# Selective scan on eight cores: softplus by one ScalarE table, one product for dt*x, and one more state per step made by GpSimd

### What does this kernel compute?

```python
# x: (16, 128, 64, 64) float32; d_inner 256, 16 states, rank 16, 2 directions, 4096 tokens
h = silu(depthwise3x3(conv1x1(x, fc1)))             # "pre": 256 channels
xi, z = split(conv1x1(h, in_proj)); xi = silu(xi)
x_dbl = einsum(xs, x_proj_w)                        # 16 rows of dt, 16 of B, 16 of C, for each direction
dt = softplus(einsum(dt_rows, dt_proj_w) + dt_proj_b)
A = -exp(A_log)
def step(hs, inp):                                  # over the 4096 tokens, forwards and backwards
    dA = jnp.exp(dt_t[..., None] * A[None])         # "decay"
    hs = hs * dA + (dt_t * x_t)[..., None] * B_t    # "u" is the second term
    y_t = einsum(hs, C_t)                           # "hc" is hs * C_t before its sum over the states
y = y_forwards + y_backwards + skip
out = fc2(layernorm(out_proj(layernorm(y) * silu(z)))) + x     # "post"
```

### What was edited?

- dt: before, ScalarE made |v| and max(v, 0) of the projection v (two instructions for each half, from PSUM), then exp(-|v|) and ln(1 + ...) over both halves, and GpSimd added the two parts, half by half. Now ScalarE's Softplus function makes dt itself. The first half is copied out of PSUM at slot 3, and both halves go through Softplus at slot 5, between two table loads.
- dtx: GpSimd's two products of 512 columns at slots 10 and 11 become one of 1024 at slot 11 (12 in the first step).
- Each list of exchanged states has one more state; the slots are moved.
- In the setup the first two loads of B and C move from ScalarE's queue to SyncE's, and the first step's decay of state 0 comes ahead of the copies of dtx.
- Waits on the positive part become waits on dt. At the end two factors take other buffers.

```diff
-EXCHANGED_EARLY = ((2, 15), (8, 4), (11, 8))
-EXCHANGED = ((4, 0), (6, 3), (8, 5), (11, 8))
-EXCHANGED_POST = ((4, 0), (6, 2), (9, 5))
-EXCHANGED_ALONE = ((4, 0), (6, 3), (8, 5), (11, 8))
-EXCHANGED_POST_ALONE = ((7, 3), (10, 7))
+EXCHANGED_EARLY = ((2, 15), (8, 4), (10, 6), (13, 9))
+EXCHANGED = ((4, 0), (6, 2), (8, 5), (11, 7), (13, 9))
+EXCHANGED_POST = ((4, 0), (6, 2), (9, 5), (12, 8))
+EXCHANGED_ALONE = ((4, 0), (6, 2), (8, 5), (11, 7), (13, 9))
+EXCHANGED_POST_ALONE = ((5, 1), (7, 3), (11, 8))
+DTX_SLOT, FIRST_DTX_SLOT = 11, 12
...
-            def dt_linear(s1, a, bank=pre_bank):
-
-                act.wait_ge(s_dtp, 2 * s1 + a + 1)
-                if a == 0:
-
-                    wait(act, s_dt, HALVES * s1)
-                run(dt_exp[:, a, :], bank[:, :], ACT.Abs, bias=dt_b[:, a:a + 1]).then_inc(s_abs, 1)
-                run(dt_lin[:, a, :], bank[:, :], ACT.Relu, bias=dt_b[:, a:a + 1]).then_inc(s_lin, 1)
-
-            def dt_softplus(s1):
-
-
-                act.wait_ge(s_abs, 2 * s1 + 2)
-                run(dt_exp[:, :, :], dt_exp[:, :, :], ACT.Exp, scale=-1.0).then_inc(s_e, 1)
-                act.wait_ge(s_e, s1 + 1)
-                run(dt_exp[:, :, :], dt_exp[:, :, :], ACT.Ln, bias=1.0).then_inc(s_ln, 1)
+            def copy_first_half(s1):
+
+                act.wait_ge(s_dtp, 2 * s1 + 1)
+                run(dt_lin[:, :], pre_bank[:, :], ACT.Identity, bias=dt_b[:, 0:1]).then_inc(s_lin, 1)
+
+            def softplus_halves(s1):
+
+                act.wait_ge(s_lin, s1)
+                run(dt[s1 % 2][:, 0, :], dt_lin[:, :], ACT.Softplus).then_inc(s_dt, 1)
+                act.wait_ge(s_dtp, 2 * s1 + 2)
+                run(dt[s1 % 2][:, 1, :], pre_bank[:, :], ACT.Softplus, bias=dt_b[:, 1:2]).then_inc(s_dt, 1)
...
+            nc.scalar.preload_act_table_set(SOFTPLUS_SET)
             for a in range(HALVES):
-                dt_linear(0, a, (pre_bank, post_bank)[a])
-            load_bc(0, 0, 0)
-            load_bc(0, 0, 1)
+                act.wait_ge(s_dtp, a + 1)
+                run(dt[0][:, a, :], (pre_bank, post_bank)[a][:, :], ACT.Softplus, bias=dt_b[:, a:a + 1]).then_inc(s_dt, 1)
             nc.scalar.preload_act_table_set(LN_EXP_SET)
-            dt_softplus(0)
+            decays(0, 0)
             for a in (1, 0):
                 fill_dtx(0, a)
-            for n in (0, 1):
-                decays(0, n)
+            decays(0, 1)
...
-                    if n in ((7, 8) if st.first else (3, 4)) and not st.last:
-                        dt_linear(s + 1, n - (7 if st.first else 3))
+                    if n == (7 if st.first else 3) and not st.last:
+                        copy_first_half(s + 1)
...
+                    if n == (9 if st.first else 5) and not st.last:
+                        if st.early is not None:
                             nc.scalar.preload_act_table_set(SILU_SET)
                             silu_hidden(st.early, post_bank)
-                            nc.scalar.preload_act_table_set(LN_EXP_SET)
+                        nc.scalar.preload_act_table_set(SOFTPLUS_SET)
+                        softplus_halves(s + 1)
+                        nc.scalar.preload_act_table_set(LN_EXP_SET)
...
-                if a == 0:
-                    pool.wait_ge(s_ln, s1 + 1)
-                    pool.wait_ge(s_lin, 2 * s1 + 2)
-                G.tensor_tensor(dt[par][:, a, :], dt_exp[:, a, :], dt_lin[:, a, :], ALU.add).then_inc(s_dt, 1)
...
-                pool.wait_ge(s_dt, HALVES * s1 + a + 1)
-                G.tensor_tensor(dtx[:, a, :], dt[par][:, a, :], xi[par][:, a, :], ALU.mult).then_inc(s_dtx, 1)
+            def dt_times_x(s1, par):
+
+                pool.wait_ge(s_xi_in, xi_in_count(s1))
+                if s1 < DIRECT:
+                    pool.wait_ge(s_xia, 2 * s1 + 2)
+                wait(pool, s_fill, HALVES * s1)
+                wait(pool, s_su, swapped_before(STATES * s1))
+                pool.wait_ge(s_dt, HALVES * (s1 + 1))
+                G.tensor_tensor(dtx[:, :, :], dt[par][:, :, :], xi[par][:, :, :], ALU.mult).then_inc(s_dtx, 1)
```

More of the change, by code:

```diff
@@ L105 @@
 SILU_SET = "silu_and_others"
+SOFTPLUS_SET = "softplus"
 class Step:
@@ L301, in build @@
         low_rows = sb("low_rows", [LOW, WIN])
-        dt_lin = sb("dt_lin", [P, HALVES, WIN])
-        dt_exp = sb("dt_exp", [P, HALVES, WIN])
+        dt_lin = sb("dt_lin", [P, WIN])
         skip = sb("skip", [P, HALVES, WIN])
@@ L344, in build @@
         z_banks = [y_bank[:, i * BLOCKS // 2:(i + 1) * BLOCKS // 2, :].rearrange("p j n -> p (j n)") for i in range(2)]
-        gate_w, gate_b = dt_lin, dt_exp
+        gate_w, gate_b = xi[0], skip
         x_end = hidden[:, :, :].rearrange("p a n -> p (a n)")
@@ L412, in build @@
         s_dtp = sem("dt_projected")
[L413 to L416, removed]
+        s_lin = sem("dt_first_half_copied")
         s_dt = sem("dt_ready")
@@ L533, in load_window @@
                 wait(sp, s_xi_st, 16 * (b * PRES + 2 * win + 2))
-                wait(sp, s_dtx, HALVES * (s1 - 1))
+                wait(sp, s_dtx, s1 - 1)
                 wait(sp, s_low, s1)
                 if s1 % WINS == 0:
-                    wait(sp, s_lin, HALVES * s1)
+                    wait(sp, s_dt, HALVES * s1)
                     load_directions_weights(k)
@@ L586, in load_bc @@
                 sp.dma_start(bc_rows[:, at:at + 2, :, :], src).then_inc(s_bc[m % C_PAIRS], 16)
+            sp.wait_ge(s_setup_dve, SETUP_DVE)
+            for m in (0, 1):
+                load_bc(0, m)
             def step(st):
@@ L688, in dt_proj @@
                 else:
-                    pe.wait_ge(s_lin, 2 * s1 + 1)
+                    pe.wait_ge(s_lin, s1)
                 mm(pre_bank[:, :], dt_w[:, a * P:(a + 1) * P], low_rows[0:RANK, :],
@@ L818, in _ @@
             conv_alone(3, z_banks[1])
-            pe.wait_ge(s_lin, 2)
+            pe.wait_ge(s_dt, HALVES)
             xi_alone(2, pre_bank)
@@ L876, in step @@
                         if n == (9 if st.first else 7):
-                            pe.wait_ge(s_lin, 2 * (s + 1) + 2)
+                            pe.wait_ge(s_dt, HALVES * (s + 2))
                             for a in range(HALVES):
@@ L1061, in silu_xi @@
                     wait(act, s_low, q // 2 - 1)
-                    wait(act, s_dtx, HALVES * (q // 2 - 1))
+                    wait(act, s_dtx, q // 2 - 1)
                 silu_in(xi_at(q), bank, 0, s_xia)
@@ L1089, in copy_low @@
                     nc.scalar.dma_start(bc_dram[par, :, c, :], low_rows[rows, :]).then_inc(s_bcst, 16)
[L1091 to L1098, removed]
             def fill_dtx(s1, a):
-                act.wait_ge(s_dtx, HALVES * s1 + a + 1)
+                act.wait_ge(s_dtx, s1 + 1)
                 wait(act, (s_u0, s_u1)[a], plain_before(s1 * STATES))
                 nc.scalar.copy(dtx_bank[a][:, :], dtx[:, a, :]).then_inc(s_fill, 1)
-            def dt_linear(s1, a, bank=pre_bank):
-                act.wait_ge(s_dtp, 2 * s1 + a + 1)
-                if a == 0:
-                    wait(act, s_dt, HALVES * s1)
-                run(dt_exp[:, a, :], bank[:, :], ACT.Abs, bias=dt_b[:, a:a + 1]).then_inc(s_abs, 1)
-                run(dt_lin[:, a, :], bank[:, :], ACT.Relu, bias=dt_b[:, a:a + 1]).then_inc(s_lin, 1)
-            def dt_softplus(s1):
-                act.wait_ge(s_abs, 2 * s1 + 2)
-                run(dt_exp[:, :, :], dt_exp[:, :, :], ACT.Exp, scale=-1.0).then_inc(s_e, 1)
-                act.wait_ge(s_e, s1 + 1)
-                run(dt_exp[:, :, :], dt_exp[:, :, :], ACT.Ln, bias=1.0).then_inc(s_ln, 1)
+            def copy_first_half(s1):
[6 more added lines that the diff above has]
+                run(dt[s1 % 2][:, 1, :], pre_bank[:, :], ACT.Softplus, bias=dt_b[:, 1:2]).then_inc(s_dt, 1)
             def decays(s, n):
@@ L1285, in step @@
                         swapped_decays(s, n + 1)
-                    if st.early is not None:
-                        if n == (9 if st.first else 5):
+                    if n == (9 if st.first else 5) and not st.last:
+                        if st.early is not None:
                             nc.scalar.preload_act_table_set(SILU_SET)
                             silu_hidden(st.early, post_bank)
-                            nc.scalar.preload_act_table_set(LN_EXP_SET)
+                        nc.scalar.preload_act_table_set(SOFTPLUS_SET)
+                        softplus_halves(s + 1)
+                        nc.scalar.preload_act_table_set(LN_EXP_SET)
+                    if st.early is not None:
                         if n == (10 if st.first else 7):
@@ L1300, in step @@
                         total_y(s, st.p1)
-                    if n == (9 if st.first else 5) and not st.last:
-                        dt_softplus(s + 1)
                     if n == 15 and not st.last:
@@ L1354, in _ @@
             act.wait_ge(s_z_in, 16 * end)
+            act.wait_ge(s_skip_y, end)
             for a in range(HALVES):
@@ L1431, in _ @@
```

(15 more changed lines are left out.)

### Where does the old version spend its time?

One profiled execution on the slowest core, in us unless ns is written; L12 is line 12 of the kernel. 1 busy time (PEld: TensorE's weight loads), 2 busy tenths in 40 slices (PEclk: granted clock), 3 DMA queues, 4 the chain that ended last, 5 costly groups with the idle time before them and its releaser, 6 DMA issues.

```text
span 1825.1 us, 22876 instructions; the slowest of 8 cores (1815.3 to 1825.1 us)
## 1 busy us (share of the span) xinstructions
PE 1420.6 (78%) x7034; PEld 1078.3 (59%) x7034; DVE 1726.8 (95%) x1971; ACT 1350.2 (74%) x2513; POOL 1634.5 (90%) x824
## 2 busy tenths in 40 slices
PE   7899988987787788888878877776667677767767
PEld 5687766766565556666556655554445455555556
DVE  1779999999999999999998999999999999999996
ACT  2677888878667888888988776765555677788776
POOL 0388999999999999999999999999999899999995
PEclk9788899998889999998998887786556677777788
DMA  3564555565455555567556555564545555555551
GB/s 97 155 205 167 177 191 178 195 198 196 174 194 202 185 171 189 194 202 192 184 176 211 178 192 198 171 200 166 178 166 177 186 189 166 178 195 183 182 187 51
DMA packets 102253, 327.46 MB, mean 179 GB/s; under 512 B 35798, under 2 KB 53344, under 8 KB 69364
## 3 DMA queue, kind: packets, MB, share of 16 engines
q1 hardware_dynamic: 99124, 321.66, 53.5%
q10 hardware_dynamic: 3008, 4.36, 0.8%
HBM read 302.92 MB, written 23.07 MB: 179 GB/s over the span
## 4 chain that ended last, share of the span: by engine, by line
POOL 32%; issue 27%; DVE 23%; PE 9%; ACT 7%; DMA 2%; DVEq 0%; POOLq 0%; SPq 0%; ACTq 0%
POOL hc L1620 21%; DVE h L1465 16%; DVE u_bank L1458 6%; POOL decay L1607 4%; PE y_bank L646 3%; POOL dt L1592 3%; POOL dtx L1602 2%; ACT decay L1130 2%; PE post_bank L656 2%; ACT gated L1205 1%; ACT u_bank L1150 1%; PE pre_bank L690 1%; DMA h<-in_dw_rep 1%; POOL rstd L1574 1%; DMA bc_rows<-bc_scratch 1%
## 5 line engine op out<-in xcount | busy, mean ns | idle before, releaser
L1620 POOL TENSOR_TENSOR hc<-h,bc_rows 128x1024 f32<-128x1024 f32 x512 | 1202.2, 2363 | 149.2 <-DVE h L1465 120.0
L1465 DVE TENSOR_TENSOR_SCAN h<-decay,carry,u_bank 128x512 f32<-128x512 f32 x726 | 891.6, 1277 | 0.2 <-ACT carry L1144 0.2
L646 PE MATMUL y_bank<-ident,hc 128*128 128x128 f32 x4096 | 659.5, 316 | 277.3 <-POOL hc L1620 241.8
L646 PEld LDWEIGHTS y_bank<-ident,hc 128*128 128x128 f32 x4096 | 552.5, 163 | 450.0 <-POOL hc L1620 346.7
L1130 ACT ACTIVATE decay<-dt,A 128x512 f32<-128x512 f32 x836 | 553.7, 715 | 108.8 <-DVE h L1465 107.4
L1458 DVE TENSOR_TENSOR u_bank<-dtx_bank,bc_rows 128x512 f32<-128x512 f32 x836 | 536.6, 694 | 5.2 <-DMA bc_rows<-bc_scratch 4.2
L1607 POOL TENSOR_TENSOR decay<-dtx,bc_rows 128x1024 f32<-128x1024 f32 x94 | 222.5, 2367 | 10.1 <-DMA bc_rows<-bc_scratch 10.1
L1465 DVE TENSOR_TENSOR_SCAN h<-u_bank,carry,decay 128x512 f32<-128x512 f32 x170 | 208.2, 1272 | 14.8 <-issue 12.8
L1150 ACT ACTIVATE u_bank<-dt,A 128x512 f32<-128x512 f32 x188 | 128.6, 688 | 100.0 <-DVE h L1465 99.6
L656 PE MATMUL post_bank<-x_halo,conv_w 128*128 128x256 f32 x504 | 134.5, 418 | 14.2 <-ACT xi L1044 11.2
L1465 DVE TENSOR_TENSOR_SCAN h<-decay,u_bank 128x512 f32<-128x512 f32 x110 | 127.7, 1203 | 11.8 <-ACT carry L1144 11.8
(11 more groups left out here) (188 smaller groups left out, 1488.0 us busy)
## 6 DMA issues: line engine op xcount, KB each, us to landing
bc_rows<-bc_scratch SPq DMA_DIRECT2D x254, 1024.0 KB, 5.4
xi<-xi_scratch SPq DMA_DIRECT2D x24, 512.0 KB, 7.4
z_in<-z_scratch SPq DMA_DIRECT2D x16, 512.0 KB, 6.1
z_scratch<-z_out SPq DMA_DIRECT2D x29, 256.0 KB, 6.8
xi_scratch<-xi SPq DMA_DIRECT2D x16, 256.0 KB, 6.7
xi_scratch<-xi_out SPq DMA_DIRECT2D x16, 256.0 KB, 6.8
x_in<-in_x SPq DMA_DIRECT2D x15, 256.0 KB, 6.8
out<-result SPq DMA_DIRECT2D x15, 256.0 KB, 2.8
```

Source lines behind the costliest of these rows:

```text
L646: return mm(out, in_, ident[:, :], is_transpose=True, start=start, stop=True, skip_group_check=True)
L1465: V.tensor_tensor_scan(h[:, n % RING, a, way], rows[0], rows[1], 0.0 if st.fresh else carry[:, n, a:a + 1], ALU.mult, ALU.add).then_inc(do ...
L1620: G.tensor_tensor(hc[:, n % RING, :, :], h[:, n % RING, :, :], bc_rows[:, n % C_RING, 1, :].rearrange("p (a n) -> p a n", a=1).broadcast_t ...
```

### How fast was the old version?

| | before |
|---|---|
| measured, median of 3 runs (range) | 1824.24 us (1821.03 to 1825.96) |
| the profiled execution's span, slowest core | 1825.1 us |
| VectorE (DVE) busy | 1726.8 us, 95% |
| GpSimd (POOL) busy | 1634.5 us, 90% |
| TensorE (PE) busy | 1420.6 us, 78% |
| ScalarE (ACT) busy | 1350.2 us, 74% |
| DMA, mean | 179 GB/s |

### What was predicted before the run?

VectorE was taken to bound most of the kernel. Gains of 29 us where it leads, 4 us in nine forward steps and 2 us in setup made 35 at most; less 7, 1824 - 28 = 1796 us, range 1781 to 1812.

### What happened to the run time?

The kernel now needs 2.5% more time.

The kernel became slower: 1869.57 us, the median of 4 runs (1868.13 to 1875.69), against 1825.1 us for the kernel before beside it (4 runs, 1821.03 to 1828.43). The ratio is 1.0246, with a 95% interval of 1.0224 to 1.0268. The prediction was 1796 us, with a range of 1781 to 1812 us.

The account below looks back on a forecast made before the run.

Parts of the forecast that it names:

- about even: ScalarE, each step: two 1.06 us passes and three PSUM readings saved roughly balance table loads of 1.28 us and two Softplus passes.
- over 18% of every stage idle: ScalarE, all stages: over 18% of its time was idle before the change.
- VectorE loses 40 to 43 us of products, 1.3 us a step.: VectorE, 31 steps: 62 u products move off it, saving 40 to 43 us, 1.3 us per step.
- GpSimd loses 12 us.: GpSimd: 73.4 us of new products, against 79.2 us of sums gone and cheaper dtx, leaves 12 us less, 0.4 per step.
- Each step where VectorE leads can gain 1.3 us.: The 22 steps or so where VectorE is busier than GpSimd: each can gain 1.3 us, 29 us together.
- A fifth taken off for two engines that wait for one another.: VectorE and GpSimd, within 2% almost everywhere, wait for each other over a ring of four states: 7 us off the gain.
- The way to the other side: Slot 5: Softplus between loads holds ScalarE about 4 us; VectorE waiting 1.5 us more per step gives about 1835 us; slower 0.06.

### Why was the prediction wrong?

The forecast was 1796 us, 28 us faster; the measurement was 1869.57 us, 44 us slower. A reminder of the terms: an exchanged state is one whose u GpSimd makes instead of VectorE, and whose decay ScalarE therefore writes to the PSUM bank in which VectorE's u otherwise stands. The change added one such state to every step but the first, and put ScalarE's Softplus between two table loads into every step but the last.

**The main cause** is the pair of ScalarE table loads that Softplus needs in every step, in a queue that VectorE waits for. With the new lists of exchanged states kept, a function that needs no table of its own in place of Softplus took the kernel from 1.0246 to 0.9981 of the time before: 2.65%, or 48 us (43 us by the times themselves). With the old lists it was 1.0115 against 0.9904, 38 us (33 us by the times). The loads are 1.283 us each and 55 in number (two in 24 steps, one more in 7), 71 us on an engine that was busy 72% of the time; 33 to 48 us of them ended up in the kernel's time.

The Trainium skill, page "ScalarE: Activation LUTs", section "What ACT_TABLE_LOAD costs", gives about 1283 ns for the load and about 1380 ns more for a drain, 2.66 us for each switch. The trace agrees with the load. It doesn't show the drain: a load began at 1581.27 us and the Softplus behind it at 1582.57, 1.30 us later. Here the measurement decides.

**The failed step: ScalarE was held to be "about even" and to have "over 18% of every stage idle", so it was left out of the sum.** The sum of its work was indeed even, 1350.2 against 1340.0 us. But its idle time was no reserve. It arises because ScalarE writes the decay of an exchanged state to the PSUM bank which the scan of the state before reads. It must wait there for VectorE, and its instructions run in the order of the program, so nothing behind that decay gets ahead either. That idle time was 99.6 us before and 178.0 us after; with the old lists and the loads it was 104.9 us, so it is the added states that made it grow. In step 27 ScalarE could make the second half of state 5's decay only at 1579.22 us. From there it worked without a pause, the two loads and the Softplus between them from 1581.27 to 1585.07 (3.8 us), until the first half of state 7's decay was ready at 1588.95. VectorE had only 5.9 us of work in that time, and waited 3.96 us. The same place without the loads had a wait of 1.14 us. Before the change, ScalarE's part at slot 5 (the place of state 5 in a step) was two passes of 1.06 us.

Not only exchanged states feel the queue. In steps 10 to 17 a copy for the norm stood right behind the second load, and VectorE waited 1.6 to 1.8 us for it in each, 13.2 us in all, with the added states and with the old lists alike; without the loads this wait was gone.

**VectorE loses 40 to 43 us of products, 1.3 us a step.** Somewhat too much. Its products for u fell by 45.5 us, but each overlaps its neighbours by about 0.1 us, and its whole busy time fell by 34.9 us, 1.1 us a step.

**GpSimd loses 12 us.** Right by its rows: 79.2 us of sums and 5.9 us of dtx less, 72.7 us of new products, together 12.4 us. Its whole busy time fell by 7.7 us, from 1634.5 to 1626.8.

**"Each step where VectorE leads can gain 1.3 us." This failed too.** The gain was there and was given back in the same step. In steps 2 to 6 VectorE's work fell from 53.0 to 52.0 us, and a wait of 2.5 us before the new exchanged state 10 made the step 54.4 us. That state's decay is queued behind two table loads and four Silu passes that were there before. With the table loads of Softplus taken out, these waits stood unchanged. So the added states alone cost time too: 0.77% (14 us) with no Softplus loads, and 1.31% (24 us) with them. Without the Softplus loads all the rest of the change gained 0.2%, 3.5 us, where 28 us were forecast.

**A fifth taken off for two engines that wait for one another.** The wrong pair. The waits of VectorE's scans for GpSimd were 5.3 us before and 6.2 us after, by the releasers that the profile names; those for ScalarE's decays of exchanged states were 81.5 us after. Without the loads and without the added states, so with the dt sum gone and dtx as one product, the kernel took 0.9904 of the time before, 18 us less. The three parts add up, as differences of the ratios: -18 us for the relief, +14 us for the added states, +48 us for the loads, 44 us in all. The lengths of steps 1 to 31 in the traces divide it a little otherwise: -10, +16 and +41 us.

**The way to the other side** named in the forecast, exchanged decays held up at slot 5 by Softplus between two loads, was the mechanism, and had been priced at 1.5 us a step, with a chance of 6% for slower. In steps 24 to 30 it was 3.2 to 4.0 us a step. What was not seen is that there the two parts of the change meet. The last eight steps took 434.9 us with neither the loads nor the added states, 432.3 with the loads alone, 435.8 with the added states alone, and 454.6 with both. The reason is seen in the order of time: the new exchanged state 5 keeps ScalarE from starting the loads until the scan of state 4 is done, and then exchanged state 7 comes after only one plain state. Elsewhere the parts did not add to more than their sum: in steps 1 to 6 each alone cost 7 us against neither, and both together 8.

Placement confirms, in part, that it is the queue and not the number of states. With the same number in the last eight steps, but states 4 and 6 for 5 and 7, so that their decays stand ahead of the loads, the wait before state 7 went and these steps took 440.6 us for 454.6. But the next exchanged state, 11, then waited 2.9 us for its decay behind a norm and four other decays on ScalarE. By the trace GpSimd's product for that state ended 0.5 us before the decay did, so it alone would have kept VectorE waiting for about 2.4 us (an estimate from those ends); GpSimd had itself waited 4.5 us for ScalarE's part of the norm. No run separates the two. Nor was it tried to put Softplus at another slot, or the decay of state 7 ahead of the four plain decays that ScalarE makes just before it.

### What carries over to other kernels?

An engine's idle share is a reserve only if its work can be done ahead. Before adding work to an in-order queue, look at what stands right behind it: if that is something the bounding engine waits for and that can't be started early, up to the full length of the addition shows there, table loads included (2.6 us of loads made waits of 1.7 to 2.8 us in the steps looked at). Two moves that look independent, one which ties an engine more closely to another and one which puts a burst on it, should be priced together, and the strongest way to the other side should be sized from the trace's order in time before it is given a small chance.

### What did the runs show of the hardware that was not expected?

A table load was 1283 ns whatever set it loaded, and the next instruction of ScalarE began 1.30 us after the load did. Softplus costs no more than Relu for 512 columns: 0.67 us from PSUM, 0.63 against 0.62 us from SBUF. Where VectorE's scan waited for a decay of ScalarE, it began 0.09 or 0.19 us after that instruction's end, in all 38 waits of the kernel after.
